# A decoder layer's input stage: earlier loads of the attention operands, a reordered first key tile and turned tiles in all PSUM banks

**Profiler page.** The page is one execution under the profiler, slowest core; times in us unless marked ns, Lnnn a source line. Parts: engine busy times, 40 slices in busy tenths (PEclk is TensorE's granted clock), DMA queues, the critical chain, the costliest instruction groups (busy, mean ns, idle before and its releaser), DMA issues.

```text
span 929.7 us, 15525 instructions
## 1 busy us (share of the span) xinstructions
PE 815.5 (88%) x5786; PEld 425.4 (46%) x5786; DVE 652.8 (70%) x1390; ACT 435.2 (47%) x860; POOL 321.1 (35%) x305
## 2 busy tenths in 40 slices
PE   4899689999999999799986689875689999999987
PEld 2675233333333333366664223224556655656643
DVE  7875457888888886568786567626277778778771
ACT  4465415777677778124244256543333424424410
POOL 2000003777677778210100134443132423423320
PEclk9899899999999999999997577857699999999998
DMA  8664622232322322201225431101001011011011
GB/s 327 239 231 137 185 69 81 77 93 69 109 70 88 90 78 88 80 24 47 76 72 191 160 99 60 48 30 31 1 1 24 24 46 40 6 45 34 1 35 56
DMA packets 75772, 75.81 MB, mean 82 GB/s; under 512 B 37509, under 2 KB 63893, under 8 KB 75062
## 3 DMA queue, kind: packets, MB, share of 16 engines
q1 hardware_dynamic: 75142, 68.77, 23.9%
q10 hardware_dynamic: 560, 6.12, 1.8%
HBM read 53.56 MB, written 21.04 MB: 80 GB/s over the span
## 4 chain that ended last, share of the span: by engine, by line
PE 63%; DVE 15%; ACT 7%; issue 5%; SPq 4%; DMA 3%; POOL 3%; DVEq 0%; ACTq 0%; POOLq 0%; PEldq 0%
PE psum L1693 6%; PE psum L2056 6%; PE psum L1775 5%; PE psum L1826 4%; DVE m_neg L1311 4%; PE psum L2017 4%; PE psum L1883 4%; PE psum L1890 3%; PE psum L1815 3%; PE psum L1836 3%; PE psum L2078 3%; PE psum L1983 3%; SPq L543 2%; PE psum L1961 2%; PE psum L2060 2%
## 5 line engine op out<-in xcount | busy, mean ns | idle before, releaser
L1311 DVE TENSOR_REDUCE m_neg<-psum 128x1 f32<-128x512 f32 x256 | 165.5, 682 | 34.0 <-PE psum L1775 32.0
L933 ACT ACTIVATE region_x<-psum 128x512 f32<-128x512 f32 x256 | 142.7, 597 | 55.5 <-PE psum L1815 54.0
L688 POOL TENSOR_TENSOR region_p<-region_x 128x2048 f32<-128x2048 f32 x32 | 145.2, 4538 | 38.0 <-ACT region_x L933 24.9
L1775 PE MATMUL psum<-ops 96*128 96x512 f16 x256 | 96.6, 386 | 12.6 <-DMA ops<-q_scr 8.0
L1815 PE MATMUL psum<-ops 98*128 98x512 f16 x256 | 95.5, 381 | 0.9 <-ACT region_x L933 0.8
L1693 PE MATMUL psum<-region_x,region_w 128*128 128x512 f16 x320 | 76.7, 397 | 3.0 <-ACT region_w L871 3.0
L1775 PEld LDWEIGHTS psum<-ops 96*128 96x128 f16 x256 | 24.7, 97 | 94.6 <-DVE m_neg L1311 69.1
L1826 PE MATMUL psum<-region_x,v_g 128*32 128x512 f32 x512 | 67.8, 604 | 0.0
L1883 PE MATMUL psum<-sign_o_all,region_a 128*128 128x512 f16 x256 | 60.2, 387 | 3.9 <-DVE region_p L1394 2.8
L2056 PE MATMUL psum<-region_a,c_o 128*128 128x512 f16 x256 | 59.9, 388 | 0.0
L1073 ACT ACTIVATE region_p<-psum 128x512 f32<-128x512 f32 (+2 forms) x96 | 39.1, 463 | 36.7 <-PE psum L1972 36.3
(11 more groups left out here) (253 smaller groups left out, 1615.1 us busy)
## 6 DMA issues: line engine op xcount, KB each, us to landing
ops<-q_scr SPq DMA_DIRECT2D x48, 128.0 KB, 2.5
region_a<-in_x SPq DMA_DIRECT2D x8, 512.0 KB, 9.0
region_a<-in_w_q SPq DMA_DIRECT2D x8, 512.0 KB, 7.4
region_w<-in_w_o SPq DMA_DIRECT2D x8, 512.0 KB, 3.9
region_w<-in_kern SPq DMA_DIRECT2D x16, 256.0 KB, 2.9
kern_scr<-region_w SPq DMA_DIRECT2D x32, 128.0 KB, 1.9
region_p<-in_x SPq DMA_DIRECT2D x8, 512.0 KB, 3.7
region_a<-kern_scr ACTq DMA_DIRECT2D x1, 4096.0 KB
```

Of the source, the lines that this page charges most:

```text
L688: pool.tensor_tensor(pair_sum[:, n], prob_a[:, 2 * n], prob_a[:, 2 * n + 1], ALU.add).then_inc(pair_ready, 1)
L933: act.activation(prob_a[:, kt, j, :], psum[:, (0, 4, 5)[(16 * i + n) % 3], :], ACT.Exp, scale=A_SCALE).then_inc(p_ready, 1)
L1311: dve.tensor_reduce(m_neg[:, i % 3, n:n + 1], psum[:, 1 + (16 * i + n) % 3, :], AX_X, ALU.max, negate=True).then_inc(s_max, 1)
L1775: pe.matmul(psum[:, 1 + (16 * i + n) % 3, :], qa_op[u][0:A_MAX, j, qt * P:(qt + 1) * P], k_op[u][0:A_MAX, :], start=True, stop=True).then_ ...
```

**Old kernel.**

- Time, median of 3 runs: 934.15 us (932.23 to 940.61)
- Profiled execution: 931.4 us
- Its span in the trace: 929.7 us
- TensorE matmuls busy: 815.5 us (88%)
- VectorE busy: 652.8 us (70%)
- ScalarE busy: 435.2 us (47%)
- GpSimd busy: 321.1 us (35%)
- Share of TensorE on the chain that ended last: 63%
- First score of the attention: starts at 109.91 us

**Task.**

```python
def bitnet_linear(x, weight, scale_param):
    s = jnp.maximum(jnp.mean(jnp.abs(weight), axis=1), 1e-08)
    y = jnp.einsum('bsi,oi->bso', x, jnp.sign(weight / s[:, None]))
    return y * (s * scale_param)[None, None, :]

def attn(h):                     # h: (2, 512, 1024), 32 heads, 8 key heads
    q = bitnet_linear(h, q_weight, q_scale)       # 1024 -> 1024
    k = bitnet_linear(h, k_weight, k_scale)       # 1024 -> 256
    v = bitnet_linear(h, v_weight, v_scale)       # 1024 -> 256
    ...
    p = softmax(q @ k.T / sqrt(32))               # by head, no mask
    return bitnet_linear(p @ v, o_weight, o_scale)

x = x + attn(layernorm(x))
x = x + xattn(layernorm(x), ...)
x = x + ffn(layernorm(x), ...)
```

**Patch.**

- The loads of the key and value weights go out in two halves, each behind two x tiles, and each half has a semaphore of its own.
- The first four x tiles are turned into four different pairs of PSUM banks, the order of statistics, normalising and the low parts on VectorE changes, and so does the place of the weights' signs on ScalarE.
- The first key tile is projected from the high parts as soon as these are there, and from the low parts afterwards; the second key tile is projected ahead of the matmuls for the weights' means, and the value tiles move by one place.
- The operands of the first group of heads are loaded behind the fifth early query store, those of the second behind the seventh, and those of the third behind all of them, where all three were loaded behind all eight.
- VectorE scales the output weights' means ahead of the low part of a query tile instead of behind it.

```diff
--- before.py
+++ after.py
@@ -280,6 +280,9 @@
             for semaphore, value in waits:
                 eng.wait_ge(semaphore, value)
 
+        def turn_bank(i):
+            return 2 * ((i + 2) % 4) if i < 4 else 2 * (i % 2)
+
         def stage_q(i):
             return stage[i % 4] if i < Q_EARLY else stage_late[i % 4]
 
@@ -295,7 +298,7 @@
 
         def wait_weights(eng, c, o=False):
 
-            eng.wait_ge(w_loaded[c % 2], 16 * (c // 2 + 1) + (0 if c % 2 else 32) + (64 if o else 0))
+            eng.wait_ge(w_loaded[c % 2], 16 * (c // 2 + 2) + (64 if o else 0))
 
         def run_rounds(eng, round_):
 
@@ -402,10 +405,10 @@
                 for part in range(2):
                     sp.dma_start(k_scr[part, 4 * m:4 * m + 4, b], stage[n][part]).then_inc(staged_out[n], 16)
 
-            for i in range(4):
-                load_x(i)
             for u in range(2):
-                sp.dma_start(kv_in[:, 4 * u:4 * u + 4, :], d["w_kv"][:, 4 * u:4 * u + 4, :]).then_inc(w_loaded[0], 16)
+                load_x(2 * u)
+                load_x(2 * u + 1)
+                sp.dma_start(kv_in[:, 4 * u:4 * u + 4, :], d["w_kv"][:, 4 * u:4 * u + 4, :]).then_inc(w_loaded[u], 16)
             sp.dma_start(cols[:], d["cols"]).then_inc(s_const, 16)
             sp.dma_start(scale_v, d["scale_v"]).then_inc(s_const, 16)
             sp.dma_start(pos_i[:], d["pos"]).then_inc(s_const, 16)
@@ -413,7 +416,8 @@
             for i in range(4, NT):
                 sp.wait_ge(x_slot[i - 4], 16)
                 load_x(i)
-            sp.wait_ge(w_loaded[0], 32)
+            for u in range(2):
+                sp.wait_ge(w_loaded[u], 16)
             for c in range(4):
                 load_q(c)
             for n in range(R4):
@@ -478,12 +482,17 @@
                 store_q(i)
                 if i + 2 < KC:
                     load_o(i + 2)
-            sp.wait_ge(lora_stored, 16 * R4)
-            sp.wait_ge(made, 5)
+                if i == 4:
+                    sp.wait_ge(lora_stored, 16 * R4)
+                    sp.wait_ge(made, 5)
+                    for u in range(4):
+                        sp.wait_ge(staged_out[u], K_STORED + 32)
+                    load_qk(0)
+                if i == 6:
+                    load_qk(1)
             for u in range(4):
                 sp.wait_ge(staged_out[u], K_STORED + 64)
-            for k in range(3):
-                load_qk(k)
+            load_qk(2)
             sp.wait_ge(c_ready, 3 + 2 * R4)
             sp.wait_ge(abs_summed, 14 + KC - 1)
             load_kern(0)
@@ -844,7 +853,7 @@
                 act.wait_ge(xT_done, i + 1)
                 for h in range(2):
                     act.activation(xnT_hi[:, 4 * h:4 * h + 4, i * P:(i + 1) * P],
-                                   psum[:, 2 * (i % 2) + h, :].rearrange("p (c n) -> p c n", c=4), ACT.Copy).then_inc(xT_hi, 1)
+                                   psum[:, turn_bank(i) + h, :].rearrange("p (c n) -> p c n", c=4), ACT.Copy).then_inc(xT_hi, 1)
 
             def sign_q(c):
                 wait_weights(act, c)
@@ -868,15 +877,15 @@
                 act.activation(stage_q(i)[0], psum[:, Q_BANKS[i % 4], :], ACT.Identity, scale=c_q[:, i // 2:i // 2 + 1]).then_inc(qk_hi, 1)
 
             def sign_kv(u):
+                act.wait_ge(w_loaded[u], 16)
                 act.activation(sign_qkv[:, 4 * u:4 * u + 4, D:QKV], kv_in[:, 4 * u:4 * u + 4, :], ACT.Sign).then_inc(signs_done, 1)
 
+            sign_kv(0)
             turned_hi(0)
             turned_hi(1)
-            act.wait_ge(w_loaded[0], 32)
-            sign_kv(0)
+            sign_kv(1)
             turned_hi(2)
             turned_hi(3)
-            sign_kv(1)
             for u in range(2):
                 act.wait_ge(signs_done, 1 + u)
                 act.activation(kv_in[:, 4 * u:4 * u + 4, :], kv_in[:, 4 * u:4 * u + 4, :], ACT.Abs).then_inc(signs_done, 1)
@@ -1197,7 +1206,7 @@
                 for h in range(2):
                     dve.wait_ge(xT_hi, 2 * i + h + 1)
                     dve.tensor_tensor(xnT_lo[:, 4 * h:4 * h + 4, i * P:(i + 1) * P],
-                                      psum[:, 2 * (i % 2) + h, :].rearrange("p (c n) -> p c n", c=4),
+                                      psum[:, turn_bank(i) + h, :].rearrange("p (c n) -> p c n", c=4),
                                       xnT_hi[:, 4 * h:4 * h + 4, i * P:(i + 1) * P], ALU.subtract).then_inc(xT_free, 1)
 
             def abs_kv_sum(c):
@@ -1232,15 +1241,12 @@
                 dve.scalar_tensor_tensor(stage_q(i)[1], psum[:, Q_BANKS[i % 4], :], c_q[:, i // 2:i // 2 + 1], stage_q(i)[0],
                                          ALU.mult, ALU.subtract).then_inc(qk_lo, 1)
 
-            statistics(0)
-            statistics(1)
-            apply(0)
-            for i in range(2, 4):
-                statistics(i)
-                apply(i - 1)
-                turned_lo(i - 2)
-            apply(3)
-            for i in range(2, 4):
+            for u in range(2):
+                for i in range(2 * u, 2 * u + 2):
+                    statistics(i)
+                for i in range(2 * u, 2 * u + 2):
+                    apply(i)
+            for i in range(4):
                 turned_lo(i)
             statistics(4)
             statistics(5)
@@ -1319,11 +1325,11 @@
             for i in range(Q_EARLY, NI):
                 for n in early_scores(i, 0):
                     maximum(n // 16, n % 16)
+                if Q_EARLY + 2 <= i < Q_EARLY + 4:
+                    scale_out(i - Q_EARLY - 2)
                 q_lo(i)
                 for n in early_scores(i, 1):
                     maximum(n // 16, n % 16)
-                if Q_EARLY + 2 <= i < Q_EARLY + 4:
-                    scale_out(i - Q_EARLY - 2)
                 if i == Q_EARLY + 4:
                     max_lo(0)
 
@@ -1682,23 +1688,23 @@
                 pe.wait_ge(xn_ready, i + 1)
                 pe.wait_ge(xT_free, 2 * i + 2)
                 for c in range(KC):
-                    mm = pe.transpose(psum[:, 2 * (i % 2) + c // 4, (c % 4) * P:(c % 4 + 1) * P], x_a[:, i, c * P:(c + 1) * P], ident[:])
+                    mm = pe.transpose(psum[:, turn_bank(i) + c // 4, (c % 4) * P:(c % 4 + 1) * P], x_a[:, i, c * P:(c + 1) * P], ident[:])
                 mm.then_inc(xT_done, 1)
 
-            def project(bank, width, weights, tokens, swap=False, chunks=range(KC)):
+            def project(bank, width, weights, tokens, swap=False, chunks=range(KC), parts=range(2)):
                 for c in chunks:
-                    for part in range(2):
+                    for part in parts:
                         x = (xnT_hi, xnT_lo)[part]
                         w = weights(c)
                         mm = pe.matmul(psum[:, bank, 0:width], *((x[:, c, tokens], w) if swap else (w, x[:, c, tokens])),
                                        start=(c == 0 and part == 0), stop=(c == KC - 1 and part == 1))
                 return mm
 
-            def project_k(n):
+            def project_k(n, chunks=range(KC), parts=range(2)):
                 b, m = n // 2, n % 2
                 if n >= 2:
                     pe.wait_ge(qk_lo, n - 1)
-                project(4 + n % 2, S, lambda c: sign_qkv[:, c, D + m * P:D + (m + 1) * P], slice(b * S, (b + 1) * S)).then_inc(qk_mm, 1)
+                return project(4 + n % 2, S, lambda c: sign_qkv[:, c, D + m * P:D + (m + 1) * P], slice(b * S, (b + 1) * S), chunks=chunks, parts=parts)
 
             def project_v(i):
                 pe.wait_ge(v_ready, i + 1)
@@ -1709,20 +1715,24 @@
             pe.sem_inc(v_ready, 2)
             for i in range(4):
                 turn_x(i)
-            pe.wait_ge(signs_done, 2)
+            pe.wait_ge(xT_hi, 2 * 4)
+            pe.wait_ge(xT_free, 2 + 4)
+            for u in range(2):
+                pe.wait_ge(signs_done, u + 1)
+                project_k(0, range(4 * u, 4 * u + 4), (0,))
             pe.wait_ge(xT_free, 2 * 4 + 4)
-            project_k(0)
+            project_k(0, parts=(1,)).then_inc(qk_mm, 1)
             turn_x(4)
+            project_k(1).then_inc(qk_mm, 1)
             pe.wait_ge(abs_summed, 7)
             for m in range(2):
                 pe.matmul(psum[:, 6, KVD + m:KVD + m + 1], abs_kv[:, m * P:(m + 1) * P], mean_w[:, 0:1], start=True, stop=True)
             pe.matmul(psum[:, 6, 0:KVD], mean_w, abs_kv[:, KVD:], start=True, stop=True).then_inc(means_done, 1)
             turn_x(5)
-            project_k(1)
+            project_v(0)
             turn_x(6)
-            project_v(0)
+            project_v(1)
             turn_x(7)
-            project_v(1)
             project_v(2)
             project_v(3)
             pe.wait_ge(xT_free, 2 * NT + 4)
@@ -1733,7 +1743,7 @@
                         mm = pe.matmul(psum[k * 64:(k + 1) * 64, 2 * m + h, :], gate, lora_b[:, 2 * m + k, h * 512:(h + 1) * 512], start=True, stop=True)
                     mm.then_inc(lora_mm, 1)
             for n in range(2, 4):
-                project_k(n)
```

(1 more changed line is left out.)

**After the run.** Faster: a run takes 0.8% less time than it did.

The kernel after takes 927.09 us against 934.39 us before (medians of 20 runs each, measured together); the ratio is 0.992 with a 95% interval of 0.990 to 0.994, that is 7.3 us less. The profiled execution of the kernel after took 931.98 us with a span of 930.2 us. It is the slowest of its 20 (920.8 to 932.0), and that of before (931.4) one of the fastest of its own (930.7 to 940.6), so their spans say nothing of the change; the stages have to be compared one by one.

What follows compares the result with a forecast made beforehand. The prediction took TensorE to bound the changed stages, so its idle time counts. Gains of 3.0, 6.4 and 4.9 us sum to 14.3 us, taking 934 to 920 us, with a range of 912 to 928 us.

Steps and rivals of the forecast that it cites:

- the input part: Front part: the second key tile fills TensorE's 3.09 us wait for the sums behind the weights' means; 3.0 us gained.
- the early scores: First scores: operands land before TensorE is ready; the fourth score ends near 108.0 instead of 114.4 us; 6.4 us gained.
- the scaling of the output weights' means: Before the second mean: the 2.92 us wait and the slow clock behind it go; 4.9 us gained.
- The strongest way to no gain: X tiles two and three delay VectorE's front 3 us or more, attention loads delay the |w_o| sum; time about 930 us.
- The assumption about these means: Front part: the means of the key and value weights start where they did, within 0.5 us.
- The loop passes the gain on: Attention loop: it starts earlier as a whole and nothing in it changes, so the 14 us carry to the end.

**Why the prediction was right in direction and twice too large.**

The kernel was forecast to take 920 us, 14.3 us less than before, with 912 to 928 as its range. It took 927.1 us, inside the range by 0.9 us, but the gain was 7.3 us, 0.8%, so of the forecast outcomes it was "within 1%" (given a chance of 0.23) and not "faster by over 1%" (0.74). The forecast was the sum of three gains: 3.0 us in the input part, 6.4 us at the early scores and 4.9 us at the scaling of the output weights' means. The last one came as forecast, the second came half, the first did not come at all. Both errors point the same way, and it is only the width of the range that holds them.

**The main cause.** Two of the three parts of the change take idle time of TensorE away (of its 7.73 us wait for the operands of the first score about half, and the whole 2.92 us wait before the second mean of the output weights), and the third, the input part, brings nothing. With the operand loads moved alone, TensorE was 3.2 us earlier at the end of the query tiles; with the scaling of the output weights' means moved alone, 4.9 us; with the input part alone, 0.9 us later. The sum is 7.2 us; with all three, TensorE was 7.8 us earlier there (0.8 us late at the first query, 3.7 us won up to the first mean of the output weights, 4.9 us up to the second) and 7.2 us earlier at 477 us, and the time fell by 7.3 us. The timed ratios agree: 0.997, 0.995 and 1.001 alone, 0.992 together, though the first and the third have intervals (0.994 to 1.000 and 0.998 to 1.004) that reach no change.

**The scaling: right, with its size.** The prediction was that TensorE's wait of 2.92 us before the second mean of the output weights goes, since VectorE now scales the first half before it turns to a query tile, and the slow clock behind that wait with it, 4.9 us in all. Measured alone: 4.9 us.

**The early scores: right in mechanism, the term mis-sized at 6.4 us, worth 3.2.** That the scores would wait for the maxima behind VectorE's last sum of absolute values instead of for their operands was right: with the loads alone moved, the first score started at 102.0 us (before at 109.9) and the fourth ended at 108.8 (before at 114.4, forecast 108.0). What failed is that those 6.4 us were carried on from the fourth score to the end of the stage as they stood, and the price of the new wait was put at nothing. In the kernel before, the slow clock behind the 7.73 us wait for operands fell on the matmuls ahead of the fourth score, so it was over when that score came. Now a wait of 3.68 us stands right before the fourth score, and the slow clock falls on the matmuls behind it: eight of them take 3.62 us where they took 1.89, and 2.4 of the 5.6 us won go there. The granted clock in the traces is either full (2.4 GHz, eight such matmuls in 1.89 us) or half (1.2 GHz, up to 3.62 us), and TensorE had idled for 2.9 us or more ahead of each slow stretch among the scores. The Trainium skill, in "TensorE: Matmul & The Clock Gate", Part 1, says that the clock has only these two levels, idling bringing the lower one; among the scores the traces agree. The strongest way to no gain that was named beside the forecast came true in part here: with the whole change the last load of the output weights, which VectorE's sum stands behind, took 5.4 us instead of 3.9, and the fourth score started at 109.54 us instead of 108.22 with the loads alone. With the second group's operands held back the load took 4.15 us. Its time varies (4.1 to 6.9 us in four profiles with those operand loads beside it, 3.8 to 4.2 in four without), and the one run made to quicken it moved the first mean by 0.1 us only, since the first score then waited 3.02 us for its own operands.

**The input part: wrong, 3.0 us forecast, nothing gained (0.9 us later).** TensorE had waited 3.09 us for the sums behind the means of the key and value weights, and the second key tile was moved ahead to fill that wait. The step that failed was the one that took the filled wait for time won. VectorE is what this stretch waits for. With one further edit, which takes out a wait for PSUM banks that the change had kept (next paragraph), the means started at 30.43 us, as before the change (30.57), and TensorE had by then done one key tile more; it then waited 0.53 + 1.55 + 1.03 = 3.1 us for VectorE, and the matmuls that follow the value tiles started at 46.35 us, before at 46.38. The idle time had only moved.

**The assumption about these means: wrong by 2.2 us.** They were forecast to stay within 0.5 us, and started at 32.78 instead of 30.57. The cause is that old wait: TensorE still waits for VectorE to free two pairs of PSUM banks before it turns the third tile, though that tile now has a pair of its own. With the wait taken out for the first four tiles, the third was turned at 14.22 us instead of 16.94, and the means were back at 30.43. So the later x tiles, which the forecast named as the danger here, cost nothing at the means. At the first scores nothing was left of the 2.35 us: the fourth started at 109.74 us, against 109.54 with the wait, since the last load of the output weights reached ScalarE at 105.59 in place of 105.39.

**The loop passes the gain on: right up to 477 us, open behind it.** TensorE's lead over the kernel before goes through the attention loop at 5.5 to 7.2 us. A stretch at the lower clock at the loop's entry (granted clock 0.86 from 140 to 165 us, 1.00 in the kernel before) costs 1.8 us of it. TensorE had waited only 0.86 us at a time ahead of it, and two variants with a wait of 0.85 us at the same place kept the full clock there, so what lowered it stays open. Near 390 us it is the kernel before that has a stretch at the lower clock and the kernel after that has none, and 1.5 us come back. Behind 480 us single executions differ by more than the change is worth, so that the profiled pair ends level (0.6 us apart) while 20 timed runs of each are 7.3 us apart. That the late part adds nothing in the median is what the closeness of 7.2 and 7.3 us suggests, but it may be luck: in three variants of four timed runs each, the lead at 477 us and the timed gain were 7.4 and 13.1 us, 6.6 and 10.2 us, 9.3 and 8.3 us. No run shows it directly.

**What to carry to other kernels.**

Before a filled wait is counted as time won, look at what the engine needs next: if the next few steps all wait for another engine's chain, the wait only moves, and its price is read where the two engines meet again, not where the gap was. Where a wait is replaced by a shorter one, count the slow clock behind the new one too. And when buffers are multiplied, look for every wait that was written for the old number: it goes on holding (here it kept the third tile back by 2.7 us).

**What the runs showed of the hardware beside this.**

Near 500 us a small store can land late while large transfers are under way, and ScalarE, which needs its tile free, waits. The waits of ScalarE for such a store between 480 and 545 us, kernel before and then kernel after (us in total, times, longest):

```profile
ACT hi_st L985 <- DMA qk_scr<-hi_st: 8.1, 1, 8.1
```

```profile
ACT hi_st L994 <- DMA qk_scr<-hi_st: 9.2, 1, 9.2
```

The two are not the same wait: the kernel before has it one round of stores later (ScalarE goes on at 524.7 us, in the kernel after at 508.4). In this stretch a load of 4 MB and one of 1.5 MB, issued by ScalarE, are under way on another queue. In the kernel after, a 32 KB store to scratch (L552) landed 14.6 us after its issue; in four of the eight profiled kernels the chain runs through such a store of 14.6 to 15.1 us, and those four lost 3.2 to 4.9 us on the kernel before between 477 and 529 us; the other three lost or won less than 0.5 us. In the four, the first of ScalarE's loads goes out between 0.6 us before and 0.2 us behind the last store of its round; in the three it goes out 3.1 to 3.4 us behind it. That fits a store that is caught by the loads, but the kernel before has the two 0.5 us apart and no wait for that store, so it is not shown. The Trainium skill, in "DMA: Bandwidth & Descriptors", Queues, rings and completion order, says that a DMA engine takes turns between its queues a packet at a time. The traces show the small store late beside the large loads; they do not show the turns.
